# Third layer's attention worked on in place in PSUM

### Which function is being tuned?

```python
def _L2_gnn_ref(x, edge_index, W, att):
    N, E, IN_CH, H, C = (50000, 25000, 256, 4, 64)
    n = x.shape[0]
    src, dst = (edge_index[0], edge_index[1])
    Wh = (x @ W.T).reshape(n, H, C)
    e_src = jnp.einsum('ehc,hc->eh', Wh[src], att[:, :C])
    e_dst = jnp.einsum('ehc,hc->eh', Wh[dst], att[:, C:])
    e = jax.nn.leaky_relu(e_src + e_dst, negative_slope=0.2)
    e_max = jax.ops.segment_max(e, dst, num_segments=n)
    e_exp = jnp.exp(e - e_max[dst])
    denom = jax.ops.segment_sum(e_exp, dst, num_segments=n)
    alpha = e_exp / (denom[dst] + 1e-16)
    agg = jax.ops.segment_sum(alpha[:, :, None] * Wh[src], dst, num_segments=n)
    return jax.nn.elu(agg.reshape(n, H * C))
...
x = _layernorm(x + _L2_gnn_ref(x, edge_index, L2_gnn_W, L2_gnn_att), axis=-1)
```

### What does the change do?

Values stay in the projection's PSUM banks; VectorE multiplies them there in place by the spread weights, and the running sum reads the products from PSUM. The leaky score is written back over the score's bank, and the division over the bank of the transposed sums. ScalarE's two value copies go; the raised part is added in two halves, one for each bank; the ELU's first step on ScalarE (Relu) reads the two banks and is moved one round ahead of its second (Exp). TensorE may refill a bank only when the last in-place user is done, and its order within a round, like ScalarE's, is changed.

```diff
-        value = sb("value", [P, H, CH], slots=NEAR)
-        score, slight = sb("score", [heads, CH], slots=NEAR), sb("slight", [heads, CH], slots=NEAR)
+        slight = sb("slight", [heads, CH], slots=NEAR)
...
                 def front_scores(c, u, turn):
-                    pe.wait_ge(leaky.sem, leaky.at(c - 1))
+                    pe.wait_ge(gapped.sem, gapped.at(c - 1))
...
                 def project(c, u, turn, half):
-                    pe.wait_ge(proj_out.sem, proj_out.at(c - 1, half + 1))
+                    pe.wait_ge(ran.sem, ran.at(c - 1, half + 1))
...
                 def turn_back(c, u, turn):
-                    pe.wait_ge(parted.sem, parted.at(c))
                     pe.wait_ge(ran.sem, ran.at(c))
-                    pe.wait_ge(divided.sem, divided.at(c - 1))
+                    pe.wait_ge(lowered.sem, lowered.at(c - 1))
...
-                written_out(SL, (0, turn_src), (-1, partial(project, half=0)), (0, turn_dst), (-1, partial(project, half=1)),
-                            (-3, turn_back), (-2, turn_denominators), (0, front_scores))
+                written_out(SL, (0, turn_src), (0, turn_dst), (-3, turn_back), (-2, turn_denominators), (0, front_scores),
+                            (-1, partial(project, half=0)), (-1, partial(project, half=1)))
...
-                def copy_values(c, u, turn, h):
-                    act.wait_ge(parted.sem, parted.at(c - NEAR))
-                    act.wait_ge(projected.sem, projected.at(c, h + 1))
-                    act.copy(value[u % NEAR][:, h, :], proj_ps[h][:]).then_inc(proj_out.sem, 1)
-
...
-                def elu_part(c, u, turn):
-                    act.wait_ge(divided.sem, divided.at(c))
+                def elu_low(c, u, turn):
                     act.wait_ge(fused.sem, fused.at(c - NEAR))
-                    act.activation(low[u % NEAR][:], res[u % NEAR][:], ACT.Relu, scale=-1.0).then_inc(lowered.sem, 1)
+                    for n in range(2):
+                        act.wait_ge(raised.sem, raised.at(c, n + 1))
+                        ins = act.activation(low[u % NEAR][:, 2 * n:2 * n + 2, :].rearrange("p t f -> p (t f)"), back_ps[n][:],
+                                             ACT.Relu, scale=-1.0)
+                    ins.then_inc(lowered.sem, 1)
+
+                def elu_exp(c, u, turn):
                     act.wait_ge(lowered.sem, lowered.at(c))
                     act.activation(low[u % NEAR][:], low[u % NEAR][:], ACT.Exp, scale=-1.0).then_inc(elu_e.sem, 1)
...
-                written_out(SL, (0, copy_src), (-1, partial(copy_values, h=0)), (0, copy_dst), (-1, partial(copy_values, h=1)),
-                            (-5, root), (-1, exponentials), (-4, elu_part), (0, fifth), (-6, norm_rows))
+                written_out(SL, (0, copy_src), (0, copy_dst), (-5, root), (-1, exponentials), (-4, elu_exp), (0, fifth),
+                            (-3, elu_low), (-6, norm_rows))
...
-                    dve.tensor_tensor(score[now][:], slight[now][:], score_ps[0:heads, :], ALU.max).then_inc(leaky.sem, 1)
+                    dve.tensor_tensor(score_ps[0:heads, :], slight[now][:], score_ps[0:heads, :], ALU.max
+                                      ).then_inc(leaky.sem, 1)
...
-                    dve.tensor_tensor_scan(top_m[now][:, 1:CH + 1], score[now][:], reset[u % FAR][:], top_m[before][:, CH:CH + 1],
+                    dve.tensor_tensor_scan(top_m[now][:, 1:CH + 1], score_ps[0:heads, :], reset[u % FAR][:], top_m[before][:, CH:CH + 1],
                                            ALU.max, ALU.add).then_inc(maxed.sem, 2)
...
-                    dve.tensor_tensor(shifted[:], score[now][:], top_m[now][:, 0:CH], ALU.subtract).then_inc(gapped.sem, 1)
+                    dve.tensor_tensor(shifted[:], score_ps[0:heads, :], top_m[now][:, 0:CH], ALU.subtract).then_inc(gapped.sem, 1)
...
-                    dve.tensor_tensor(part[:, h, :], spread[now][:, h, 1, :], value[now][:, h, :], ALU.mult
+                    dve.wait_ge(projected.sem, projected.at(c, h + 1))
+                    dve.tensor_tensor(proj_ps[h][:], spread[now][:, h, 1, :], proj_ps[h][:], ALU.mult
                                       ).then_inc(parted.sem, 1)
...
-                    dve.tensor_tensor_scan(acc[now][:, h, :], spread[now][:, h, 0, :], part[:, h, :], acc[before][:, h, CH - 1:CH],
+                    dve.tensor_tensor_scan(acc[now][:, h, :], spread[now][:, h, 0, :], proj_ps[h][:], acc[before][:, h, CH - 1:CH],
                                            ALU.mult, ALU.add).then_inc(ran.sem, 1)
...
                         dve.tensor_tensor(
-                            res[u % NEAR][:, at, :].rearrange("p t (n c) -> p (t n) c", n=heads),
+                            back_ps[n][:].rearrange("p (m c) -> p m c", c=CPH),
                             back_ps[n][:].rearrange("p (m c) -> p m c", c=CPH),
...
-                    dve.scalar_tensor_tensor(dst_rows[u][:], res[u % NEAR][:], 0.0, dst_rows[u][:], ALU.max, ALU.add
-                                             ).then_inc(raised.sem, 1)
+                    for n in range(2):
+                        rows = dst_rows[u][:, 2 * n:2 * n + 2, :].rearrange("p t f -> p (t f)")
+                        dve.wait_ge(divided.sem, divided.at(c, n + 1))
+                        dve.scalar_tensor_tensor(rows, back_ps[n][:], 0.0, rows, ALU.max, ALU.add).then_inc(raised.sem, 1)
...
-                            (-2, partial(numerators, h=1)), (-3, divide), (-4, raise_rows), (-4, lower_rows),
+                            (-2, partial(numerators, h=1)), (-3, divide), (-3, raise_rows), (-4, lower_rows),
```

More of the change, by code:

```diff
@@ L1736, in gat_pass @@
         den = sb("den", [heads, CH], slots=NEAR)
-        part, acc = sb1("part", [P, H, CH]), sb("acc", [P, H, CH], slots=NEAR)
+        acc = sb("acc", [P, H, CH], slots=NEAR)
         inv = sb("inv", [P, TPC, heads], slots=NEAR)
-        res, low = sb("res", [P, TPC, C], slots=NEAR), sb("low", [P, TPC, C], slots=NEAR)
+        low = sb("low", [P, TPC, C], slots=NEAR)
         stats, mean_var = sb("stats", [P, TPC, 6], slots=NEAR), sb("mean_var", [P, TPC, 2], slots=FAR)
@@ L1754, in gat_pass @@
         turned, in_T = T("turned", 2), T("in_T", 2)
-        projected, proj_out = T("projected", H), T("proj_out", H)
+        projected = T("projected", H)
         scored, slighted, leaky = T("scored"), T("slighted"), T("leaky")
@@ L1762, in gat_pass @@
         lowered, elu_e = T("lowered"), T("elu_e")
-        raised, fused = T("raised"), T("fused")
+        raised, fused = T("raised", 2), T("fused")
         stat_ok, aggregated, rooted = T("stat_ok"), T("aggregated"), T("rooted")
@@ L1882, in turn_back @@
                             ins.then_inc(back.sem, 1)
-                written_out(SL, (0, turn_src), (-1, partial(project, half=0)), (0, turn_dst), (-1, partial(project, half=1)),
-                            (-3, turn_back), (-2, turn_denominators), (0, front_scores))
+                written_out(SL, (0, turn_src), (0, turn_dst), (-3, turn_back), (-2, turn_denominators), (0, front_scores),
+                            (-1, partial(project, half=0)), (-1, partial(project, half=1)))
             @block.scalar
             def _(act):
-                for t in (in_T, proj_out, slighted, exped, elu_e, lowered, rooted, normed):
+                for t in (in_T, slighted, exped, elu_e, lowered, rooted, normed):
                     t.open(act)
@@ L1987, in numerators @@
                     if h == 0:
-                        dve.wait_ge(proj_out.sem, proj_out.at(c))
                         dve.wait_ge(spread_in[u].sem, spread_in[u].at(turn))
@@ L1999, in divide @@
                     dve.wait_ge(inverted.sem, inverted.at(c))
-                    dve.wait_ge(elu_e.sem, elu_e.at(c - NEAR))
                     for n in range(2):
@@ L2010, in raise_rows @@
                 def raise_rows(c, u, turn):
-                    dve.wait_ge(divided.sem, divided.at(c))
                     dve.wait_ge(turned.sem, turned.at(c))
-                    dve.scalar_tensor_tensor(dst_rows[u][:], res[u % NEAR][:], 0.0, dst_rows[u][:], ALU.max, ALU.add
-                                             ).then_inc(raised.sem, 1)
+                    for n in range(2):
+                        rows = dst_rows[u][:, 2 * n:2 * n + 2, :].rearrange("p t f -> p (t f)")
+                        dve.wait_ge(divided.sem, divided.at(c, n + 1))
+                        dve.scalar_tensor_tensor(rows, back_ps[n][:], 0.0, rows, ALU.max, ALU.add).then_inc(raised.sem, 1)
                 def lower_rows(c, u, turn):
```

### What did one profiled run look like?

The page is one execution under the profiler, slowest core; times in us unless marked ns, Lnnn a source line. Parts: engine busy times, 40 slices in busy tenths (PEclk is TensorE's granted clock), DMA queues, the critical chain, the costliest instruction groups (busy, mean ns, idle before and its releaser), DMA issues. The chain is left out here.

```text
span 6300.2 us, 90018 instructions
## 1 busy us (share of the span) xinstructions
PE 4755.4 (75%) x20400; PEld 3091.5 (49%) x20400; DVE 4737.6 (75%) x11014; ACT 2902.9 (46%) x6182; POOL 3702.0 (59%) x3737
## 2 busy tenths in 40 slices
PE   7899945999979978656855777576666488998665
PEld 2444423444448867555744222233333376776555
DVE  8777774766657754696466899798777577999898
ACT  0588831333327753101300677566656432333677
POOL 0466634777750027676766777677887576776000
PEclk9999977999989989757977888798888699999777
DMA  7222214555559977676767788665455476776998
GB/s 312 54 41 41 41 30 114 156 157 149 147 158 360 364 258 229 185 199 186 228 197 224 261 296 303 243 163 141 135 141 142 120 227 213 228 228 204 331 336 298
DMA packets 609068, 1234.88 MB, mean 196 GB/s; under 512 B 178232, under 2 KB 400526, under 8 KB 608940
## 3 DMA queue, kind: packets, MB, share of 16 engines
q1 hardware_dynamic: 268420, 483.94, 27.1%
q10 hardware_dynamic: 186960, 436.48, 18.0%
q0 software_dynamic: 153568, 313.14, 17.6%
HBM read 813.58 MB, written 492.45 MB: 207 GB/s over the span
## 5 line engine op out<-in xcount | busy, mean ns | idle before, releaser
L1449 POOL DMA_INDIRECT node_g<-sums,node_idx x782 | 872.9, 1116 | 278.9 <-issue 230.8
L893 DVE TENSOR_TENSOR_SCAN hyp_acc<-hyp_keep,hyp_acc,hyp_turn 128x512 f32<-128x512 bf16 x392 | 480.2, 1267 | 380.7 <-PE hyp_turn L851 380.7
L832 POOL DMA_INDIRECT hyp_rows<-sums,hyp_meta x588 | 620.0, 1054 | 248.9 <-issue 165.6
L851 PE MATMUL hyp_turn<-ident,hyp_rows 128*128 128x128 f32 x1568 | 269.6, 328 | 379.4 <-DMA hyp_rows<-sums,hyp_meta 321.6
L832 POOL DMA_INDIRECT hyp_rows<-nodes,hyp_meta x196 | 195.6, 998 | 521.6 <-DMA hyp_keep<-keep_dst 464.5
L944 ACT ACTIVATE hyp_res<-hyp_row,hyp_meta 128x256 f32<-128x256 f32 x392 | 164.3, 470 | 703.2 <-PE hyp_row L864 703.2
L851 PEld LDWEIGHTS hyp_turn<-ident,hyp_rows 128*128 128x128 f32 x1568 | 216.2, 168 | 441.2 <-DMA hyp_rows<-sums,hyp_meta 313.8
L1560 ACT ACTIVATE node_res<-node_res,node_shift,node_rstd 128x256 f32<-128x256 f32 (+1 forms) x782 | 397.7, 587 | 70.2 <-DVE node_shift L1649 70.2
L864 PE MATMUL hyp_row<-w_W,hyp_acc 128*128 128x256 f32 x1568 | 363.4, 386 | 0.0
L1481 PE MATMUL node_y<-w_Ws,node_x_T 128*128 128x256 f32 x1564 | 349.3, 380 | 0.3 <-DVE node_res L1607 0.3
L1481 PE MATMUL node_y<-wT_W_root,node_x_T 128*128 128x256 f32 x1564 | 348.7, 379 | 0.8 <-DVE node_res L1607 0.8
(11 more groups left out here) (381 smaller groups left out, 13792.7 us busy)
## 6 DMA issues: line engine op xcount, KB each, us to landing
sums<-hyp_res ACTq DMA_DIRECT2D x196, 512.0 KB
nodes<-node_res ACTq DMA_DIRECT2D x130, 768.0 KB, 4.4
node_x<-nodes SPq DMA_DIRECT2D x130, 768.0 KB
att_spread<-expo SPq DMA_DIRECT2D x392, 128.0 KB
gat_spread<-expo SPq DMA_DIRECT2D x196, 256.0 KB, 5.1
delta<-fill_rows ACTq DMA_DIRECT2D x65, 768.0 KB
node_x<-in_x_dram SPq DMA_DIRECT2D x65, 768.0 KB
node_g<-delta SPq DMA_DIRECT2D x65, 768.0 KB
```

Of the source, the lines that this page charges most:

```text
L832: pool.indirect_dma_start(out=rows[u][:, t, :], out_offset=None, in_=table, in_offset=bass.IndirectOffsetOnAxis(ap=meta[u][:, IDX + t:IDX ...
L851: ins = pe.transpose(turn_ps[u % WB][:, h, t * P:(t + 1) * P], rows[u][:, t, h * P:(h + 1) * P], k.ident[:])
L893: dve.tensor_tensor_scan(acc[u][:, h, :], keep[u][:], turn_ps[u % WB][:, h, :], acc[(u - 1) % SL][:, h, CH - 1:CH], ALU.mult, ALU.add).the ...
L1449: pool.indirect_dma_start(out=g_in[u][0:parts, j, :], out_offset=None, in_=sums, in_offset=bass.IndirectOffsetOnAxis(ap=idx[u][0:parts, j: ...
```

### How long did it take before?

| | |
|---|---|
| median of three runs | 6285.35 us |
| profiled execution: time, span | 6301.93 us, 6300.2 us |
| granted TensorE clock, mean over the span | 0.875 of full speed |
| busy share of the span: PE, DVE, ACT, POOL | 75%, 75%, 46%, 59% |
| VectorE's score steps of this stage, first and last start | 4088.2 us, 4918.2 us |
| the second layer's gathers (POOL, L832, from the sums), mean of 588 | 1054 ns |
| the second layer's running sum (DVE, L893, reads its turned rows from PSUM), mean of 392 | 1267 ns |

### Faster or slower?

Run time went down by 1.3%.

The changed kernel takes 6200.82 us (median of 4 runs, 6195.31 to 6219.54) against 6286.94 us before (4 runs): a ratio of 0.9869, 95% interval 0.9847 to 0.9891, so 86 us or 1.3% faster. The forecast was 6192 us, a gain of 93.

What follows compares the result with a forecast made beforehand. The prediction took GpSimd's indirect transfers to bound the third layer's attention stage. Saving 2.0 us per chunk over 49 chunks gives 98 us, less 5 us for fill and drain leaves 93 us: 6192 us, between 6155 and 6250.

Steps and rivals of the forecast that it cites:

- GpSimd as the limit: Third layer's attention stage: GpSimd's transfers and gaps set the pace, 18.5 us per chunk against 14.2 us of VectorE work.
- work taken off ScalarE, or waits taken out of VectorE: Third layer's attention stage: either saving gains nothing by itself, since GpSimd sets the pace.
- Two SBUF inputs as the cause of the stretch: Attention stage: VectorE instructions with two SBUF inputs hold up GpSimd's transfers, 1.94 us against 1.00 us each.
- The size: Attention stage: about 70% of 2.86 us stretch per chunk goes, 2.0 us times 49 chunks, 98 us.
- What is given back: Attention stage: held banks and TensorE's late projections return some gain; 5 us taken off for fill and drain.
- The risk on the other side: Attention stage: held banks chain the engines, 19.4 us per chunk, 6330 us; chance of slower 0.07.

### Why was the prediction right, and where it was off?

The main cause, as the runs showed it: GpSimd's indirect transfers set the pace of this stage, and VectorE instructions with two SBUF inputs delayed them. The change gave the products and above all the running sum's scan an input in PSUM; the stage's 588 transfers fell from 705.0 to 612.8 us, 92.2 us, and the kernel by 86 us (6286.94 to 6200.82 us, ratio 0.9869, interval 0.9847 to 0.9891). With the scan's input alone put back in SBUF the kernel took 6264.05 us, 63 us more, and the transfers 65.8 us more.

- **GpSimd as the limit: right.** In the kernel before, its transfers and the gaps between them filled 426 of 425 us. In the changed kernel they still fill the time, at 16.2 us a chunk instead of 18.5 (forecast: 16.5). VectorE stayed below that, as forecast, with 15.1 us a chunk (14.2 before). That work taken off ScalarE, or waits taken out of VectorE, would gain nothing by themselves is not shown: no run did only that. The nearest is the kernel before with only the new orders. In it, VectorE's wait for the lowered part (74 us in 400) gave way to one for the value copies (63 us), and it took 6289.23 us, ratio 1.0006 (0.9994 to 1.0018).

- **Two SBUF inputs as the cause of the stretch: right for nearly all of it.** In the trace before, 189 transfers with such an instruction running 0.1 us after their start had a mean of 1.43 us, the other 171 one of 1.00 us. The Trainium skill's page "SBUF — State Buffer", section "Who interferes with whom", states that a VectorE instruction with two SBUF inputs contends with a GpSimd instruction that reads SBUF and that one with at most one SBUF input (outside the two-port modes) does not. The traces agree: transfers that started 0.1 to 0.2 us into the running sum's scan took 1.00 us in the mean (22 of them) where the scan reads PSUM, and 1.95 us (26) where it read SBUF alone. What the prediction left out is small: VectorE clamps the score differences ahead of the exponentials with two short instructions of a single SBUF input, and in the changed kernel the 16 transfers that started 0.1 to 0.2 us into the first of them still took 1.13 us in the mean. No run shows whether that instruction works in one of those two-port modes.

- **The size: two terms off, against each other.** The prediction took the stretch of a steady chunk, 2.86 us, for all 49 chunks, which makes 140 us, and let 70% of it go, 98 us. Over the whole stage the transfers exceeded 1.00 us each by 705.0 - 588 = 117 us, not 140: in the rounds of fill and drain fewer transfers are held. Of it 92 us went, 79%. That the product is nearly the same is luck.

- **What is given back: not borne out.** The prediction took off 5 us for fill and drain, because banks are held and TensorE's projections come last. GpSimd's idle time over the stage did not grow, it fell from 233.2 to 230.0 us. The forecast gain of 93 us still lies inside the interval of the measured one (69 to 96 us).

- **The risk on the other side: real, and one order of steps away.** The prediction's strongest counter-case was that the held banks chain the engines in order, at 6330 us. With only the values held in PSUM and TensorE's projections left early in its round, the kernel took 6553.1 us: TensorE waited 10.1 us per chunk for the running sum's scan of the chunk before, with the turns of rows and the scores queued behind it. The same kernel with the projections moved to the end of the round took 6216.37 us, 71 us less than the kernel before. So the order brings nothing by itself, and the PSUM input only pays with it; the prediction named the late projections as a cost, and they are what makes the gain possible.

- **The rest.** Of the 86 us the values with the late projections account for 71. The other 15 would be those of the score, the divided and raised rows in PSUM and ELU over two rounds, which were not run apart from each other. They are not clear of noise: the intervals of the two ratios overlap (0.9876 to 0.9909 and 0.9847 to 0.9891), though the transfers did take 11.3 us less (612.8 against 624.1 us).

### What carries over to other kernels?

Where GpSimd issues indirect transfers back to back and their mean is above the shortest ones, look at which VectorE instructions run at their starts, and give the long ones with two SBUF inputs an input in PSUM; they get no faster themselves (the scan took 1.28 us either way), and the gain is in the transfers. A bank kept for a slow consumer moves the wait into the queue of the engine that refills it. In this kernel the refill had to go to the end of that engine's round, behind all that others wait for: left early, it made the kernel 4.3% slower. Count what remains over the whole stage rather than a steady chunk times the number of chunks.

### What did the runs show of the hardware?

The delay depends on where the transfer starts, not on how long the two overlap. A transfer that starts at least 0.1 us into a VectorE instruction with two SBUF inputs and is held ends 0.8 to 0.9 us after that instruction, so it costs between nothing and 1.06 us more (the longest in the changed kernel took 2.06 us, beside lowered rows of 1.21 us); one that starts 0.2 us ahead of it isn't delayed at all. In the run with the values in PSUM and the projections last, the raised rows still had two SBUF inputs, but transfers began just ahead of them and stayed at 1.00 us (the lines of VectorE and GpSimd alone):

```profile
4504.97 1.00 POOL L1776 DMA_INDIRECT gat_src_rows<-nodes,gat_meta  x1 [0.31 <-issue]
4505.19 1.22 DVE L2007 SCALAR_TENSOR_TENSOR gat_dst_rows<-gat_res,gat_dst_rows 128x1024 f32<-128x1024 f32 x1
4506.27 1.00 POOL L1776 DMA_INDIRECT gat_dst_rows<-nodes,gat_meta  x1 [0.30 <-issue]
```

So the price of one such instruction changes with the phase between the engines: transfers that ran mostly beside the raised rows had a mean of 1.31 us in the kernel before (32 between 4150 and 4700 us) and 1.01 us here (48).

Two SBUF inputs are not the only case. In the changed kernel a transfer starts inside the first of the two instructions that clamp the score differences, which has one SBUF input:

```profile
4485.73 0.41 DVE L1965 TENSOR_SCALAR gat_diff<-gat_shifted 4x512 f32<-4x512 f32 x1
4485.88 1.12 POOL L1792 DMA_INDIRECT nodes<-gat_dst_rows,gat_meta  x1 [0.30 <-issue]
```

The transfer ends 0.86 us after that instruction, as after one with two SBUF inputs. The instruction takes only 0.41 us, so this costs the transfer about 0.1 us.
